# Output weight groups moved behind the first latent projections, prototype weights turned beside later latent units

**Trace summary.** The page is one execution under the profiler, slowest core; times in us unless marked ns, Lnnn a source line. Parts: engine busy times, 40 slices in busy tenths (PEclk is TensorE's granted clock), DMA queues, the critical chain, the costliest instruction groups (busy, mean ns, idle before and its releaser), DMA issues. The chain is left out here.

```text
span 433.8 us, 11296 instructions; the slowest of 8 cores (426.9 to 433.8 us)
## 1 busy us (share of the span) xinstructions
PE 372.7 (86%) x3621; PEld 276.6 (64%) x3621; DVE 222.8 (51%) x682; ACT 243.8 (56%) x877; POOL 160.3 (37%) x224
## 2 busy tenths in 40 slices
PE   4998899889969997999687487969879999989986
PEld 4574556578646766746464465548468877867765
DVE  2363475745654576466873484465243244354353
ACT  1245678868676786487732134654236575767222
POOL 5360147865444466268550111432021111232020
PEclk9987679999999997799999879995989999999999
DMA  5760221221541552210000000000000000000000
GB/s 147 150 188 16 69 64 45 56 64 38 145 147 33 175 137 51 51 48 3 0 2 2 0 0 2 3 2 2 0 2 3 2 2 2 5 2 2 3 24 26
DMA packets 21305, 18.54 MB, mean 43 GB/s; under 512 B 7808, under 2 KB 16320, under 8 KB 20992
## 3 DMA queue, kind: packets, MB, share of 16 engines
q1 hardware_dynamic: 18368, 13.63, 12.6%
q10 hardware_dynamic: 2880, 4.19, 3.2%
HBM read 7.32 MB, written 2.62 MB: 23 GB/s over the span
## 5 line engine op out<-in xcount | busy, mean ns | idle before, releaser
L1526 POOL TENSOR_TENSOR latent_p<-latent_p,latent_rinv 128x512 f32<-128x512 f32 (+1 forms) x96 | 83.6, 899 | 79.9 <-DVE latent_rinv L1387 79.9
L1468 ACT ACTIVATE latent_p<-bank,latent_nmax 128x128 f32<-128x128 f32 (+3 forms) x128 | 67.4, 539 | 16.1 <-DVE latent_nmax L1382 15.6
L1382 DVE TENSOR_REDUCE latent_nmax<-bank 128x1 f32<-128x384 f32 (+3 forms) x88 | 54.5, 636 | 21.8 <-PE bank L1615 21.7
L1613 PE MATMUL bank<-latent_stack,q_stack 128*128 128x128 f32 (+3 forms) x128 | 52.2, 460 | 13.4 <-ACT latent_p L1468 8.5
L1862 POOL TENSOR_TENSOR local_p<-local_p,local_rinv 128x256 f32<-128x256 f32 x32 | 19.8, 619 | 84.7 <-DVE local_rinv L1910 83.9
L1625 PE MATMUL bank<-ident,latent_p 128*128 128x128 f32 x320 | 45.2, 284 | 4.9 <-POOL latent_p L1526 3.0
L2010 ACT ACTIVATE local_p<-bank,local_nmax 128x65 f32<-128x65 f32 x128 | 38.6, 325 | 11.9 <-DVE local_nmax L1905 11.9
L1476 ACT COPY latent_pT<-bank 128x512 f32<-128x512 f32 x56 | 32.3, 593 | 20.8 <-PE bank L1625 20.4
L1625 PEld LDWEIGHTS bank<-ident,latent_p 128*128 128x128 f32 x320 | 36.8, 148 | 7.9 <-issue 7.4
L1613 PEld LDWEIGHTS bank<-latent_stack,q_stack 128*128 128x128 f32 x128 | 26.5, 210 | 23.3 <-issue 22.9
L388 PE MATMUL bank<-expert_w,moe_xnT 128*128 128x512 f32 x64 | 36.0, 671 | 2.0 <-ACT moe_wT L346 1.1
(11 more groups left out here) (241 smaller groups left out, 745.3 us busy)
## 6 DMA issues: line engine op xcount, KB each, us to landing
q_stack<-q_high SPq DMA_DIRECT2D x56, 64.0 KB, 2.0
q_stack<-q_low SPq DMA_DIRECT2D x56, 64.0 KB, 2.0
Wqk<-in_L_attn_w_qkv SPq DMA_DIRECT2D x2, 512.0 KB
products_per_g<-fold_buf ACTq DMA_DIRECT2D x1, 1024.0 KB, 5.3
rows_per_h<-products_per_g ACTq DMA_DIRECT2D x1, 1024.0 KB, 7.3
products_per_h<-fold_buf ACTq DMA_DIRECT2D x1, 1024.0 KB, 4.7
x_res<-in_L_attn_x_bld SPq DMA_DIRECT2D x2, 256.0 KB, 3.7
expert_w<-in_L_ffn_expert_w SPq DMA_DIRECT2D x1, 512.0 KB, 8.4
```

Of the source, the lines that this page charges most:

```text
L1382: nc.vector.tensor_reduce(self.nmax[:, u % 2, j0:j1], self.scored(u, beat), AX.X, ALU.max, negate=True).then_inc(self.mx.sem, 1)
L1468: nc.scalar.activation(self.p[:, u % self.PBUFS, j, 0:n], self.scored(u, beat)[:, j - j0, :], ACT.Exp, bias=self.nmax[:, u % 2, j:j + 1], ...
L1526: last = nc.gpsimd.tensor_tensor(pu, pu, bc(self.rinv[:, u % 4, j:j + 2], 2, end - start), ALU.mult)
L1613: nc.tensor.matmul(bank[:, j - j0, :], self.qS[:, (b * NG + g) % 2, j, qb * P:(qb + 1) * P], self.latS[:, b, 0:(qb + 1) * P], start=True, ...
```

**Timings so far.**

| what | value |
|---|---|
| median of 3 runs | 434.93 us (434.34 to 435.11) |
| profiled execution, its own time | 435.42 us |
| its span, slowest core (all: 426.9 to 433.8) | 433.8 us |
| busy share PE, DVE, ACT, POOL | 86%, 51%, 56%, 37% |
| PE idle between the projections' work and the first scores | 41.2 to 43.9 us |
| prototype turns on PE behind the projections: 9 transposes with the one ahead | 0.64 + 0.60 + 0.31 us |
| prototype copies on ACT (43.40 + 1.17 us, then until the exponentials) | 44.59 to 45.76 us |
| first exponentials on ACT | 45.8 to 47.2 us |
| granted TensorE clock, 46 to 59 us | 0.50 |

**Computes.**

```python
x = x + 0.5 * L0_ffn(layernorm(x))     # mixture of 8 experts, gate softmax with a threshold
x = x + L0_attn(layernorm(x))          # 16 heads, causal, keys and values from a latent of 32
x = x + 0.5 * L0_ffn(layernorm(x))
x = x + 0.5 * L1_ffn(layernorm(x))     # 32 prototypes, the 2 nearest, rank 16: B then A
x = x + L1_attn(layernorm(x))          # windows of 80 keys plus the first, heads mixed by w_th
x = x + 0.5 * L1_ffn(layernorm(x))

def L0_attn(x):                        # H = 16, HD = 64, LD = 32
    q = einsum('bld,dhk->blhk', x, Wq)
    latent = einsum('bld,dc->blc', x, Wkv_down)
    k = einsum('blc,chk->blhk', latent, Wk_up)
    v = einsum('blc,chk->blhk', latent, Wv_up)
    attn = softmax(causal(einsum('bqhd,bkhd->bhqk', q, k) / 8))
    return einsum('bqhd,hdo->bqo', einsum('bhqk,bkhd->bqhd', attn, v), Wout)
```

**Modification.** Group 5 leaves the prologue beside the mixture (`BEFORE` is 5), and groups 5 and 6 are computed on TensorE behind the three projections; ScalarE copies both behind the exponentials of unit 0 instead of ahead of them. The prototype weights are loaded into `rows_per_h` (free at that time) instead of the probability buffers, are no longer groups, and are turned in six ticks ahead of `Weights` beside latent steps 8 and on, in the two side banks. Unit 1 of the scores no longer waits for them.

```diff
--- before.py
+++ after.py
@@ -740,8 +740,9 @@
 
 
     WARM_FIRST = 9
-    BANK = (7, 0, 2, 5, 6, 1, 7, 6, 2, 1)
-    BEFORE = 6
+    BANK = (7, 0, 2, 5, 6, 6, 7)
+    BEFORE = 5
+    TICKS = 6
     MIXTURE_PE, MIXTURE_ACT = 36, 40
 
     def __init__(self, nc, m, a, latent, weights):
@@ -769,10 +770,11 @@
         self.T0q = carve(p, P, NC * P).rearrange("p (c n) -> p c n", c=NC)
         self.T0kv = carve(p, P, 2 * NC * LD).rearrange("p (c n) -> p c n", c=2 * NC)
         self.T0k, self.T0v = self.T0kv[:, 0:NC, :], self.T0kv[:, NC:2 * NC, :]
-        self.Bn = carve(p, P, NR).rearrange("p (c n) -> p c n", n=P)
         at = 0
-        self.An = carve(pT, P, NR)
-        self.protos = carve(pT, NPROTO, P)
+        self.Bn = carve(m.rows, P, NR).rearrange("p (c n) -> p c n", n=P)
+        self.An = carve(m.rows, P, NR)
+        self.protos = carve(m.rows, NPROTO, P)
+        at = 0
         self.causal = carve(pT, P, P)
         self.window = carve(pT, P, 2 * HG * KW).rearrange("p (a h k) -> p a h k", a=2, h=HG)
         self.back = carve(pT, P, NPROTO).bitcast(mybir.dt.int32)
@@ -803,12 +805,13 @@
         self.proto_transposes = [(m.protoT[:, :], [self.protos], all_proto),
                                  (m.BT[:, :, :], [self.Bn[:, c, :] for c in range(NR // P)], all_proto),
                                  (m.AT[:, :, :], [self.An[:, c * P:(c + 1) * P] for c in range(NR // P)], all_proto)]
-        self.groups = len(self.transposes) + 4 + len(self.proto_transposes)
+        self.groups = len(self.transposes) + 4
+        self.turned, self.turned_sb = sem("proto_weights_transposed"), sem("proto_weights_copied")
         m.first_loaded = (self.first_loaded, 16 * len(self.first_loads))
         m.gate_loaded = (self.gate_loaded, 16 * len(self.gate_loads))
         m.queries_ready = (self.copied, 5)
         m.down_loaded = (self.down_loaded, 16)
-        m.prepared, m.masks_ready = (self.copied, self.groups), (self.masks_ready, 4)
+        m.prepared, m.masks_ready = (self.turned_sb, len(self.proto_transposes)), (self.masks_ready, 4)
 
     def bank(self, n):
         return self.m.banks[self.BANK[n]]
@@ -879,16 +882,47 @@
     def vector(self, dve, side):
         side.finish()
 
+    def as_copied(self, group, bank):
+
+        dst, srcs, _ = group
+        src = bank[:, 0:sum(x.shape[0] for x in srcs)]
+        return src.rearrange("p (c n) -> p c n", c=len(srcs)) if len(dst.shape) == 3 else src
+
+    def scalar_tick(self, act):
+        nc, m = self.nc, self.m
+
+        def tick(use, b, t):
+            if t % 2:
+                n = t // 2
+                act.wait_ge(self.turned, n + 1)
+                nc.scalar.copy(self.proto_transposes[n][0], self.as_copied(self.proto_transposes[n], m.side[n % 2])).then_inc(self.turned_sb, 1)
+        return tick
+
+    def tensor_tick(self, pe):
+        nc, m = self.nc, self.m
+
+        def tick(use, b, t):
+            if t % 2:
+                return
+            n = t // 2
+            _, srcs, loaded = self.proto_transposes[n]
+            rows = srcs[0].shape[0]
+            pe.wait_ge(*loaded)
+            if n == 0:
+                pe.wait_ge(*m.side_free_for_weights)
+            elif n >= 2:
+                pe.wait_ge(self.turned_sb, n - 1)
+            for j, src in enumerate(srcs):
+                last = nc.tensor.transpose(m.side[n % 2][:, j * rows:(j + 1) * rows], src, m.ident[0:rows, 0:rows])
+            last.then_inc(self.turned, 1)
+        return tick
+
     def scalar_groups(self, act):
 
         nc, m = self.nc, self.m
 
         def copy_transposes(n, group):
-            dst, srcs, _ = group
-            src = self.bank(n)[:, 0:sum(x.shape[0] for x in srcs)]
-            if len(dst.shape) == 3:
-                src = src.rearrange("p (c n) -> p c n", c=len(srcs))
-            nc.scalar.copy(dst, src).then_inc(self.copied, 1)
+            nc.scalar.copy(group[0], self.as_copied(group, self.bank(n))).then_inc(self.copied, 1)
 
         def copy_queries(n, s):
             Wqk0 = m.Wqk0[:, :].rearrange("p (c s n) -> p c s n", s=2, n=LD)
@@ -906,10 +940,8 @@
                 copy_transposes(n, self.transposes[n])
             elif n < 5:
                 copy_queries(n, n - 3)
-            elif n < 7:
+            else:
                 copy_outputs(n, n - 5)
-            else:
-                copy_transposes(n, self.proto_transposes[n - 7])
         return group
 
     def scalar(self, act, side):
@@ -963,14 +995,10 @@
                 pe.wait_ge(moe.mix.sem, moe.biased(0))
                 queries(n, 1)
             elif n == 5:
-                pe.wait_ge(moe.mix.sem, moe.mixed(0, 3))
                 pe.wait_ge(self.o_loaded, 16)
                 outputs(n, 0)
-            elif n == 6:
+            else:
                 outputs(n, 1)
-            else:
-                pe.wait_ge(self.copied, (5, 3, 6)[n - 7])
-                transpose(n, self.proto_transposes[n - 7])
         return group
 
     def tensor(self, pe, side):
@@ -1065,7 +1093,7 @@
             bank = m.side[n % 2]
             if n == 0:
                 pe.wait_ge(self.loaded.sem, 16 * self.n_loads)
-                pe.wait_ge(*m.side_free_for_weights)
+                pe.wait_ge(*m.prepared)
             if max(n - 1, self.needs(n)) > 0:
 
                 pe.wait_ge(self.copied.sem, max(n - 1, self.needs(n)))
@@ -1491,8 +1519,6 @@
         act.wait_ge(self.high.sem, 1)
         self.first_copies(nc.scalar.copy, self.qh, (0, 1))
         group = self.m.prepare.scalar_groups(act)
-        for n in range(self.m.prepare.BEFORE, self.m.prepare.groups):
-            group(n)
         side.tick(12)
         for s in range(self.STEPS):
             self.m.side_steps(side, s)
@@ -1500,6 +1526,9 @@
                 for beat in range(HG):
                     if slot == self.ACT_EXP[beat]:
                         exponent(s, beat)
+                if (s, slot) == (0, self.ACT_EXP[0]):
+                    for n in range(self.m.prepare.BEFORE, self.m.prepare.groups):
+                        group(n)
                 if slot == self.ACT_COPY_A:
                     copy_back(self.turns(s - 2)[:2])
                 if slot == self.ACT_Z:
@@ -1601,9 +1630,6 @@
                 pe.wait_ge(*self.stack_written(b * NG + g))
             if u == 0:
                 pe.wait_ge(*m.masks_ready)
-            if u == 1 and beat == 0:
-
-                pe.wait_ge(*m.prepared)
             if u == self.NEAR // P and beat == 0:
                 pe.wait_ge(self.first_rest.sem, self.first_rest.at(0))
             if pack >= self.SBANKS:
@@ -1653,14 +1679,12 @@
         side.tick(4)
         turn_norm(0)
         group, before = m.prepare.tensor_groups(pe), m.prepare.BEFORE
-        group(before)
-        group(before + 1)
         pe.wait_ge(*m.queries_ready)
         pe.wait_ge(*m.down_loaded)
         for job in self.jobs[1:4]:
             project([job])
-        group(before + 2)
-        group(before + 3)
+        group(before)
+        group(before + 1)
         side.tick(12)
         for s in range(self.STEPS):
             m.side_steps(side, s)
@@ -2256,11 +2280,11 @@
             m.weights_loaded = (weights.loaded.sem, 16 * len(weights.loads(inputs)))
             m.side_free_for_weights = (moe.done.sem, moe.done.at(1))
             m.side_free_for_fold = (weights.copied.sem, weights.copied.at(0))
-            m.side_free_for_moe = {1: (prepare.copied, 8), 2: (fold.copied.sem, 5)}
+            m.side_free_for_moe = {1: (prepare.copied, prepare.groups), 2: (fold.copied.sem, 5)}
             m.m1_ready = (fold.m1_in.sem, 16)
             m.first_side = ticks("moe", moe, 0, 0)
             beside_latent0 = ticks("moe", moe, 1, 1)
-            beside_latent01 = ticks("weights", weights, 0, 0) + ticks("fold", fold, 0, 0)
+            beside_latent01 = ticks("prepare", prepare, 0, 0) + ticks("weights", weights, 0, 0) + ticks("fold", fold, 0, 0)
             beside_latent1 = ticks("moe", moe, 2, 0) + ticks("proto", proto, 0, 0)
             beside_local0 = ticks("moe", moe, 3, 1) + ticks("proto", proto, 1, 1)
             m.after_local = [ticks("proto", proto, 2 + b, b) for b in range(NB)]
@@ -2277,7 +2301,10 @@
             def side_of(engine, eng):
                 programs = {"vector": lambda x: x.vector(eng), "scalar": lambda x: x.scalar(eng),
                             "pool": lambda x: x.pool(eng), "tensor": lambda x: x.tensor(eng)}[engine]
-                return Side({"moe": programs(moe), "proto": programs(proto), "weights": programs(weights), "fold": programs(fold)})
+                nothing = lambda use, b, t: None
+                turn_prototypes = {"scalar": prepare.scalar_tick(eng), "tensor": prepare.tensor_tick(eng)}.get(engine, nothing)
+                return Side({"moe": programs(moe), "proto": programs(proto), "weights": programs(weights), "fold": programs(fold),
+                             "prepare": turn_prototypes})
 
             def start_latent(side):
```

**Predicted.** The prediction took the chain through TensorE and ScalarE into the latent steps as the bound: 434.9 + 0.2 + 0.7 = 435.8 us, with 435.4 us taken as likeliest since the granted clock may move either way; range 432.6 to 437.3.

**After the run.** Slower: a run takes 1.5% more time than it did.

The changed kernel took 441.61 us (440.45 to 442.38, 4 runs), against 435.02 us before: a ratio of 1.0152 with a 95% interval of 1.0126 to 1.0178. It is slower by 6.6 us, and 4.3 us above the upper end of the predicted range. The profiled execution took 441.95 us, with a span of 440.3 us on core 2.

A forecast was written before the change was run, and what follows sets the result against it.

The forecast's parts named there:

- the prototype turns at +0.7 us: Beside the latent steps: nine transposes (1.3 us) and three copies on busy TensorE and ScalarE hide little, costing +0.7 us.
- the copies of the output groups: Behind the first exponentials: ScalarE copies both groups, 2.34 us, ahead of the copy of moe_xnT that the gate matmuls await.
- an exponential 2.1 us earlier: At the first scores: projections begin 2.4 us earlier, moved matmuls mostly hide, so the exponentials come earlier, -2.1 us.
- about +0.2 us: At the first exponentials: sum of -2.1 us from their earlier start and +2.34 us of output copies on ScalarE.
- The strongest way to the other side: From 46 to 59 us: busier TensorE keeps full clock, early steps give back 2 us or more, for 432.9 us.

**Why the prediction was wrong.**

Forecast was 435.4 us (432.6 to 437.3), slower by a little; the kernel took 441.6 us against 435.0 before. The direction was right, the size and its source were not. A second measurement of both kernels gave 441.1 against 435.6 us.

Two steps of the prediction failed. It priced the prototype turns at +0.7 us by how busy TensorE and ScalarE were beside them, and put at nothing that they push everything behind them in the plan; that push cost the most. And it let the copies of the output groups delay only ScalarE, where TensorE waited for them too. In what follows, a unit is one query block with four heads; unit 16 is the first of sequence 1.

**The main cause: the order of transfers 80 us behind the edit.** The prototype turns are six new ticks ahead of the weight folding in a plan of fixed length, so the folding's 1 MB read from DRAM is issued 4.5 us later (120.7 to 125.2 us, medians of 8 cores), just when SyncE begins the last of the small copies of the queries that the first scores of sequence 1 need. TensorE's wait for these copies grew from 2.2 to 4.7 us on core 2, and between units 15 and 17 the median core lost 3.3 of the 5.8 us by which its span grew (2.3 of 5.8 in a second trace). With six empty ticks put into the kernel before, and nothing else, the read came 2.7 us later, the median core took 3.3 us longer, and the kernel took 438.2 us, 0.73% more than the kernel before (0.41 to 1.05%). With the read alone issued later in the changed kernel, 0.7 to 1.9 us after SyncE had begun its last copy, the last scores of unit 15 were followed by the first of unit 16 after 0.8 us instead of 4 to 5, and the kernel took 436.8 us, 0.5% more than the kernel before instead of 1.0 to 1.5%. The Trainium skill, DMA: Bandwidth & Descriptors, section "Queues, rings and completion order", says that the SyncE and ScalarE queues each have a ring on the same 16 DMA engines, and that a semaphore increment lands only after every earlier write of that engine, across its queues. The traces are in keeping with it: in the changed kernel the last 64 KB copy landed 0.2 to 0.3 us behind the 1 MB read on 7 of 8 cores, on core 2 after 7.4 us where the median copy took 2.0. Whether the copy was held by shared engines or by the order of completion, they don't tell.

**The second cause: two PSUM banks.** The prediction set ScalarE's 2.34 us of output copies against an exponential 2.1 us earlier and found about +0.2 us. Both terms were near (the first maximum came 1.75 us earlier, the copies took 2.34 us), but the step "the copies stand in front of the copy of moe_xnT" left out that they also stand in front of TensorE's turn of moe_xn: the groups had been given the mixture's two banks, and TensorE idled 4.87 us until they were copied, with ScalarE then waiting 1.43 us for TensorE. In the median, unit 1 came 2.3 us late. With the groups in two other banks it came 0.8 us late, and the kernel took 438.6 us, 0.5% more than the kernel before.

**Spread over six ticks, the prototype turns cost nothing that the traces show.** They were put at +0.7 us, since TensorE was busy 27.7 of 30 us there. From unit 8 to unit 15 the changed kernel lost nothing (+2.3 to +1.7 us), and the kernel before with empty ticks in their place neither (-0.8 to -0.6). In between both ran ahead, by 2.8 and 3.4 us at unit 10, since the folding began later, and lost that again. Done in one go at unit 8 the same turns did cost 4.9 us there, 2.0 of which came back. What mattered in the changed kernel was that they moved their neighbours, not their own 1.3 us.

**The gain by the clock didn't come.** The strongest way to the other side was that TensorE, busier from 38 to 44 us, would keep its full clock from 46 to 59 us. It idled from 44 to 48 us instead (0.01 us of work), and on core 2 the clock stayed at 0.50 from 28.5 to 62.6 us, 34.1 us where that core had 27.3 us at 0.50 before. On the 8 cores these were 27.3 to 34.1 us, before 23.8 to 27.3. The Trainium skill, TensorE: Matmul & The Clock Gate, section "Part 1: The HAM clock gate", says that "the default state is throttled, and activity releases the throttle"; from 44 to 48 us the trace agrees: next to no activity, and 0.50.

**What stays open.** From unit 24 to 28 the changed kernel loses another 1.9 us. The granted clock fell to 0.50 somewhere between 160 and 185 us on 4 of 8 cores (6 of 8 in a second trace, 1 of 8 before), and with the later read and the other banks together on 3 of 8, but also on 3 with the later read alone; whether the later stall brings these falls about, and what they cost, was not tried. Nor is it shown why the two edits together gave 9.6 us and singly less (1.9 to 4.6 us each, by which of the two measurements of the changed kernel they are set against). In the traces the two add up as far as unit 17 (2.7 and 5.5 us singly, 7.5 together); over the whole span they don't (1.9 and 3.6 us singly, 7.3 together). How much faster the kernel before would be with its read issued later was not run either.

**What to carry to other kernels.**

Work that is threaded through another stage by a plan of ticks is not free even where its engines have room: inserting ticks moves every later tick, large transfers among them, so look for what a shifted transfer meets before counting busy time. Where a computation moves into other buffers, list who else waits for those buffers: here TensorE idled 4.9 us until copies of 2.3 us were done, as these stood behind the exponentials. And issue large reads behind the small copies that the critical path waits for: here a read four ticks later brought the changed kernel from 1.0 to 1.5% above the kernel before to 0.5%.

**What the runs showed of the hardware.**

- A 1 MB read on ScalarE's queue, issued 0.1 us after SyncE had begun the last of eight 64 KB copies, held that copy until the read's own end on core 2: it landed after 7.4 us, and the scores came 7.6 us behind the read's issue. Issued 1.8 us after that copy was begun, the read landed 3.8 us behind it, and TensorE's wait was 0.55 us.
- With the 1 MB store issued 0.6 us ahead of them, SyncE needed 6.54 us to issue its eight q_high copies, against 4.95 us in the kernel before, where the store had been issued 3.4 us ahead: issuing slows down, too.
- Behind a stall of 4.7 us on TensorE from 129.4 us, core 2 had a granted clock of 0.50 from 130.9 to 137.7 us, and the first scores took 0.44 us each. In the kernel before, behind a stall of 2.2 us there, it had 0.50 from 129.5 to 132.9 us, and the first scores at 128.53 us took 0.30. On the 8 cores this stretch at 0.50 lasted 6.8 us in the median, before 3.4.
